# Selective state scan on one core: the contraction of the states in pairs of slots, with a ring of nine states

### Which function is being tuned?

```python
xr, gate = split(x @ W_in.T, 2)                 # 512 -> 2 x 1024
xc = silu(causal_conv(xr + t_emb, W_conv) + b_conv)
xn = layernorm(xc) * ln_g + ln_b
Bm, Cm, dt = split(xn @ W_xproj.T, 3)
Ad = 1 + 0.01 * tanh(dt @ W_dt.T + b_dt) * -tanh(A_log)
Bd = Bm * min(norm(xn), 1)
for t in range(1024):                           # h: 4 x 16 x 1024
    h = clip(h * Ad[t] + Bd[t] * xn[t], -10, 10)
    y[t] = sum over the 16 states of Cm[t] * h
out = x + ((y + D * xn) * silu(gate)) @ W_out.T
```

### What was edited?

Two slots (eight steps) are contracted one right after the other at every eighth step, where one slot was contracted at every fourth. The ring of states has nine places, numbered on through the chunks. VectorE now waits, before the clipping of every step 8m+1, until the first of the two slots that TensorE does at step 8m is complete, because that clipping overwrites the oldest of the eight states. The output has one buffer in place of two, which is stored in the chunk in which it was made. Some products of the chunks ahead and behind stand at other steps.

```diff
@@ -21,7 +21,7 @@
 PAIRS = T // 2
-RING = 8
+RING = 9
 XB = 4
@@ -38,8 +38,8 @@
 
-XR0_AT, XR1_AT, OUT_AT = (5, 6, 7, 8), (14, 15, 16, 17), (10, 11, 12, 14, 18, 19, 20, 22)
-GATE0_AT, GATE1_AT = (23, 24, 26, 27), (28, 30, 31, 31)
+XR0_AT, XR1_AT, OUT_AT = (5, 6, 7, 8), (14, 15, 16, 17), (10, 11, 12, 13, 18, 19, 20, 22)
+GATE0_AT, GATE1_AT = (23, 25, 26, 27), (28, 29, 30, 31)
 
@@ -157,7 +157,7 @@
         x_res = sb("x_res", [P, DM])
-        o_sb = [sb(f"o_sb{i}", [P, DM]) for i in range(2)]
+        o_sb = sb("o_sb", [P, DM])
 
@@ -387,11 +387,11 @@
                 k1, k2, pairs = val(k - 1), val(k + 2), val(k * PAIRS + 1)
-                stored_before = val((k - 2) * DMA)
+                stored_before, k0 = val((k - 1) * DMA), val(k)
                 by_h = [val(k * 2 + (3 + h)) for h in range(2)]
...
                 turned = val(job_a(k, A_XT) + 1) if front1 else None
-                at_back, at_prev, at_next = val((k - 2) * T), val((k - 1) * T), val((k + 4) * T)
+                at_prev, at_next = val((k - 1) * T), val((k + 4) * T)
                 if front2b:
@@ -407,21 +407,19 @@
                     sp.dma_start(x_res[:, :], x[:, bass.ds(at_prev, T), :]).then_inc(res_loaded, DMA)
-                if has(k, 2, NCH):
-                    if has(k, 3, NCH):
-                        sp.wait_ge(stored, stored_before)
-                    sp.dma_start(out[:, bass.ds(at_back, T), :], o_sb[kp][:, :]).then_inc(stored, DMA)
                 if has(k, -3, NCH - 5):
...
                     sp.dma_start(x_in[:, :], x[:, bass.ds(at_next, T), :]).then_inc(x_loaded, DMA)
+                if has(k, 1, NCH):
+                    if has(k, 2, NCH):
+                        sp.wait_ge(stored, stored_before)
+                    sp.wait_ge(out_ready, k0)
+                    sp.dma_start(out[:, bass.ds(at_prev, T), :], o_sb[:, :]).then_inc(stored, DMA)
                 if at(k, -3):
...
             chunks(sp, one)
-            sp.wait_ge(stored, DMA * (NCH - 1))
-            sp.wait_ge(out_ready, NCH)
-            sp.dma_start(out[:, S - T:S, :], o_sb[(NCH - 1) % 2][:, :]).then_inc(stored, DMA)
             sp.wait_ge(stored, DMA * NCH)
@@ -477,7 +475,7 @@
                     s = 4 * r + c
-                    mm = pe.matmul(y_ps[32 * c:32 * c + 32, :], cw[grp][:, 32 * s:32 * s + 32], g[:, t % RING, :],
+                    mm = pe.matmul(y_ps[32 * c:32 * c + 32, :], cw[grp][:, 32 * s:32 * s + 32], g[:, (k * T + t) % RING, :],
                                    start=(r == 0), stop=(r == 3), tile_position=(0, 32 * c))
@@ -661,8 +659,10 @@
                     if t == 0 and back:
+                        contract(k - 1, SLOTS - 2)
                         contract(k - 1, SLOTS - 1)
-                    if t % 4 == 0 and t > 0 and scan:
+                    if t % 8 == 0 and t > 0 and scan:
+                        contract(k, t // 4 - 2)
                         contract(k, t // 4 - 1)
@@ -679,7 +679,7 @@
                         in_quad(b_bank, b_full, x_t[k3], 0, 0, s)
-                    if t == 11 and front2b:
+                    if t == 9 and front2b:
                         to_channels(k, np_, 0)
@@ -688,7 +688,7 @@
                         in_quad(b_bank, b_full, x_t[k3], 1, 0, s)
-                    if t == 18 and front2b:
+                    if t == 20 and front2b:
                         to_channels(k, np_, 1)
@@ -745,12 +745,12 @@
 
-            def product_out(k, kp):
+            def product_out(k):
 
                 act.wait_ge(o_full, k * 3 + 3)
-                if has(k, 2, NCH):
-                    act.wait_ge(stored, (k - 1) * DMA)
-                act.activation(o_sb[kp][:, :], o_ps[:, :], ACT.Copy).then_inc(out_rows, 1)
+                if has(k, 1, NCH):
+                    act.wait_ge(stored, k * DMA)
+                act.activation(o_sb[:, :], o_ps[:, :], ACT.Copy).then_inc(out_rows, 1)
 
@@ -982,7 +982,7 @@
                 if back:
-                    product_out(k - 1, np_)
+                    product_out(k - 1)
                 if front1:
@@ -1166,12 +1166,14 @@
                         dve.wait_ge(x_bc, k * PAIRS + (t // 2 + 1))
-                    dve.scalar_tensor_tensor(out=w[:, :], in0=g[:, (t - 1) % RING, :], scalar=par[kp][:, 0, t:t + 1],
+                    dve.scalar_tensor_tensor(out=w[:, :], in0=g[:, (k * T + t - 1) % RING, :], scalar=par[kp][:, 0, t:t + 1],
                                              in1=xb[t % XB][:, :], op0=ALU.mult, op1=ALU.add).then_inc(x_used, 1)
...
                     dve.wait_ge(x_used, k * T + (t + 1))
-                    dve.tensor_scalar(g[:, t % RING, :], w[:, :], LIM, -LIM, ALU.min, ALU.max).then_inc(clipped, 1)
+                    if t % 8 == 1 and not (first and t == 1):
+                        dve.wait_ge(y_batch, k * SLOTS + t // 4 - 1)
+                    dve.tensor_scalar(g[:, (k * T + t) % RING, :], w[:, :], LIM, -LIM, ALU.min, ALU.max).then_inc(clipped, 1)
                     if has(k, 0, NCH - 3):
@@ -1215,12 +1217,12 @@
 
-            def add_x(k, kp, at_k, step):
+            def add_x(k, at_k, step):
 
...
                 pace(at_k, step)
-                pool.tensor_tensor(o_sb[kp][:, :], o_sb[kp][:, :], x_res[:, :], ALU.add).then_inc(out_ready, 1)
+                pool.tensor_tensor(o_sb[:, :], o_sb[:, :], x_res[:, :], ALU.add).then_inc(out_ready, 1)
 
@@ -1259,7 +1261,7 @@
                 if back:
-                    add_x(k - 1, np_, k, 25)
+                    add_x(k - 1, k, 25)
                 if has(k, 0, NCH - 4):
```

### Where does the old version spend its time?

How to read it: one execution, slowest core, us unless ns; L and a number is a source line. 1 busy time by engine, 2 the same in 40 slices (tenths; PEclk the granted TensorE clock), 3 DMA queues, 4 the chain that set the end, 5 groups by cost and what they waited for, 6 DMA issues and landing times.

```text
span 1484.0 us, 30338 instructions
## 1 busy us (share of the span) xinstructions
PE 1409.6 (95%) x9696; PEld 861.2 (58%) x9696; DVE 1344.6 (91%) x2540; ACT 957.9 (65%) x2407; POOL 1000.9 (67%) x955
## 2 busy tenths in 40 slices
PE   6679999999999999999999999999999999998884
PEld 6555655566566655656655666665556666654331
DVE  5599999999999999999999999999999999999993
ACT  4776677766667677666767766677776666774100
POOL 2246777777778777777787777777777777775222
PEclk8899999999999999999999999999999999999997
DMA  6333233333323233333323333332333332323300
GB/s 209 66 60 62 57 63 63 81 69 71 80 62 65 63 75 72 68 80 65 66 63 71 75 70 76 71 64 64 66 80 67 73 78 61 64 56 72 73 15 21
DMA packets 155782, 103.07 MB, mean 69 GB/s; under 512 B 74736, under 2 KB 142576, under 8 KB 155520
## 3 DMA queue, kind: packets, MB, share of 16 engines
q1 hardware_dynamic: 155648, 101.34, 31.7%
HBM read 23.71 MB, written 8.39 MB: 22 GB/s over the span
## 4 chain that ended last, share of the span: by engine, by line
PE 85%; DVE 9%; ACT 2%; issue 2%; POOL 1%; DMA 0%; POOLq 0%; SPq 0%; DVEq 0%; ACTq 0%
PE b_bank L444 23%; PE y_ps L480 15%; PE o_ps L503 15%; PE xb L465 12%; PE a_bank L444 8%; DVE w L1169 5%; PE o_ps L517 4%; DVE g L1174 3%; PE a_bank L549 2%; PE o_ps L496 2%; PE b_bank L528 1%; PE a_bank L528 1%; PE a_bank L457 1%; ACT taps L776 1%; PE o_ps L579 0%
## 5 line engine op out<-in xcount | busy, mean ns | idle before, releaser
L1169 DVE SCALAR_TENSOR_TENSOR w<-g,par,xb 128x512 f32<-128x512 f32 x1024 | 764.7, 747 | 54.3 <-PE xb L465 16.4
L1174 DVE TENSOR_SCALAR g<-w 128x512 f32<-128x512 f32 x1024 | 478.0, 467 | 25.8
L444 PEld LDWEIGHTS b_bank<-x_t,w_in_s 128*128 128x128 f32 x2944 | 349.3, 192 | 88.1 <-issue 85.7
L444 PE MATMUL b_bank<-x_t,w_in_s 128*128 128x128 f32 x2944 | 386.2, 281 | 1.7 <-ACT taps L776 0.9
L480 PE MATMUL y_ps<-g,cw 128*32 128x512 f32 x2048 | 276.6, 612 | 3.6 <-DVE g L1174 3.4
L503 PE MATMUL o_ps<-w_out_s,yg 128*128 128x512 f32 x512 | 274.6, 631 | 3.4 <-POOL yg L1214 3.4
L776 ACT ACTIVATE taps<-b_bank,vec_s 128x128 f32<-128x128 f32 x960 | 254.9, 418 | 20.7 <-PE b_bank L444 20.6
L465 PE MATMUL xb<-xs,uw 64*128 64x512 bf16 x1024 | 225.1, 436 | 19.4 <-DVE w L1169 19.3
L465 PEld LDWEIGHTS xb<-xs,uw 64*128 64x128 bf16 x1024 | 73.3, 140 | 178.2 <-issue 80.8
L1205 POOL TENSOR_TENSOR y_sum<-y_sum,d_xn 128x512 f32<-128x512 f32 x64 | 94.3, 1473 | 115.1 <-DVE w L1169 94.0
L444 PEld LDWEIGHTS a_bank<-x_t,w_in_s 128*128 128x128 f32 x1024 | 126.5, 195 | 53.0 <-issue 50.3
(11 more groups left out here) (114 smaller groups left out, 1601.8 us busy)
## 6 DMA issues: line engine op xcount, KB each, us to landing
xs<-parts SPq DMA_DIRECT2D x512, 128.0 KB
x_in<-x_d SPq DMA_DIRECT2D x32, 256.0 KB
uw<-u_turned SPq DMA_DIRECT2D x512, 4.0 KB
x_res<-x_d SPq DMA_DIRECT2D x32, 256.0 KB
out_d<-o_sb SPq DMA_DIRECT2D x32, 256.0 KB
w_in_s<-w_in_d SPq DMA_DIRECT2D x4, 512.0 KB, 7.9
w_in_s<-w_in_d SPq DMA_DIRECT2D x1, 2048.0 KB, 15.6
w_out_s<-w_out_d SPq DMA_DIRECT2D x1, 2048.0 KB, 19.6
```

What stands on the lines that cost most here:

```text
L444: mm = pe.matmul(bank[:, TOK * s:TOK * s + TOK], w_in_s[:, c, col0 + chan(jh):col0 + chan(jh) + P], src[:, c, :], start=(c == 0), stop=(c ...
L1169: dve.scalar_tensor_tensor(out=w[:, :], in0=g[:, (t - 1) % RING, :], scalar=par[kp][:, 0, t:t + 1], in1=xb[t % XB][:, :], op0=ALU.mult, op ...
L1174: dve.tensor_scalar(g[:, t % RING, :], w[:, :], LIM, -LIM, ALU.min, ALU.max).then_inc(clipped, 1)
```

### How long did it take before?

| | |
|---|---|
| time, median of 3 runs | 1484.92 us (1484.8 to 1485.35) |
| the profiled execution, its own time | 1485.92 us |
| its span in the profile | 1484.0 us |
| mean granted TensorE clock | 0.976 of full speed |
| busy: TensorE / VectorE | 1409.6 us (95%) / 1344.6 us (91%) |
| busy: ScalarE / GpSimd | 957.9 us (65%) / 1000.9 us (67%) |
| chain that ended last, by engine | TensorE 85%, VectorE 9%, ScalarE 2%, issue 2%, GpSimd 1% |
| `w`, 1024 times | 764.7 us, 747 ns each |
| `g`, 1024 times | 478.0 us, 467 ns each |
| contraction into `y_ps`, 2048 records | 276.6 us busy |

### What was predicted before the run?

TensorE was taken to bound the steady part, with VectorE about equally tight after the change. From 1484.9 us, 0.27 us times about 30 chunks saves 8 us and the end "gives 1 us back": 1478 us, 1468 to 1492 at 8 in 10.

### Faster or slower?

The edit hardly moved the run time (+0.5%).

The changed kernel takes 1492.68 us (median of 5, 1491.37 to 1493.82) against 1485.01 us of the kernel before in the same comparison: a ratio of 1.005, 95% interval [1.0035, 1.0064]. It is 7.7 us slower, where 1478 us was forecast.

A forecast was written before the change was run, and what follows sets the result against it.

The forecast's parts named there:

- TensorE bounds the kernel, and a pair of slots saves it 0.10 to 0.16 us: TensorE in the steady part: busy all 300 us; four pairs per chunk save 0.4 to 0.6 us, to about 42.5 us.
- VectorE by itself needs about 42.5 us for a chunk: VectorE without its 0.42 us stall and one of about 0.1 us: as tight as TensorE, so not all is kept.
- its chunk of 42.75 us: Likeliest chunk length after the change, within an expected 42.6 to 42.9 us, against 43.02 us before.
- The new wait stalls VectorE by 0.3 us at step 1: Clipping of step 1: slot ends near 691.7 us, clipping started at 691.41; some 0.3 us stall, partly replacing step 20's.
- steps 9, 17 and 25 have a margin of about zero or better: The new wait at the chunk's other three places: margin about zero or better.
- The price of the wait is the stall alone: VectorE's new wait: the prediction counted a stall of some 0.3 us and named no longer clippings.
- The moved products and the single output buffer hardly count: Products at other steps and one output buffer: hardly count, as the buffer has most of a chunk to be stored.
- The end gives 1 us back: End of the last chunk, where two slots are left in place of one: gives 1 us back.
- The way to the other side: Second slot streams no better, TensorE keeps 43.02 us, step 1 stall adds 0.3 us per chunk: 1494 us; slower overall 0.24.

### Why was the prediction wrong?

The main cause of the measured 1492.68 us (1485.01 before) is VectorE's new wait before the clipping of step 8m+1, for the first of the two slots that TensorE contracts at step 8m. With a tenth state in the ring, which lets the same wait stand one step later, the kernel took 1476.21 us; with the tenth state and the wait where the change has it, 1491.46 us. The 15.3 us between them are about 29 chunks of 0.53 us. In both of them the load of x for the last sum is left out; with the wait in its place that is worth no more than about 1 us (1491.46 against the changed kernel's 1492.68).

**TensorE bounds the kernel, and a pair of slots saves it 0.10 to 0.16 us.** Right. Two slots take 1.85 us where two single ones took 2 x 1.00: 0.15 us for a pair, 0.6 us for a chunk. Of these, 0.38 us came off the chunk (43.02 to 42.64) when the wait stood a step later; then VectorE was the limit. The Trainium skill, "TensorEngine Tiling (Array Packing)", Key Properties, says that a change of the tiling mode drains TensorE; the trace is in line with that, as the slot that needs no change of mode is the cheaper one by 0.15 us. How much of the 0.15 us is the change of mode no run separates.

**VectorE by itself needs about 42.5 us for a chunk.** Right, within 0.15 us. With the wait out of the way the chunk is 42.64 us, with no stall to speak of (0.02 us). The forecast of 1478 us is close to what the change gives when the wait costs nothing, but that is no merit of its sum. The sum had a part of a stall in its chunk of 42.75 us and, as written (1484.9 less 8 and less 1), comes to 1476 us, 2 us below the stated forecast. The changed kernel's chunk is 43.20 us: 0.45 us more than forecast, which in 31 chunks makes about 14 of the 14.7 us by which the time was missed.

**The new wait stalls VectorE by 0.3 us at step 1, part of which replaces the old stall at step 20, while steps 9, 17 and 25 have a margin of about zero or better.** This step failed, in its place and above all in its price. The margin at step 25 was read from the schedule before, in which VectorE had itself lost 0.46 us at steps 20 and 22. Counted from the `w` of step 0 (689.39), the slot of step 24, reckoned in that schedule as the prediction reckoned the one of step 0, ends at 34.3 us (723.34 + 0.36 + 1.0 - 1.0 - 689.39), and the clipping of step 25 starts at 34.3 as well (723.66). The change removes the two stalls, so VectorE asks at 33.8 us, and the slot lets it go on at 34.2. The slot cannot come earlier, because TensorE is held at one small product of step 16 (the selection, `a_bank` from `order_s` and `bcd`) until ScalarE has copied `d_xn` out of that bank, and has about 10 us of work from there to the slot. In the changed kernel the selection waits 0.32 us for those copies and starts 11.0 us after the `w` of step 9. In the kernel before it came at 11.4 us, 0.5 us behind the copies, and was not held. So the stall of 0.42 us went from step 20 to step 25, and all but 0.04 us of it stayed.

The place that was forecast, step 1, was the next one in line: with the copies of `d_xn` moved ahead in ScalarE's order, the selection started 10.5 us after the `w` of step 9 and step 25 was free, but a stall of 0.4 us stood at step 1, since TensorE has 10.86 us of work between the pairs of steps 24 and 0 and VectorE's eight steps take 10.4. The kernel took 1491.61 us. Whichever of the four waits comes first with no margin takes the stall, and easing one hands it to the next; only the deadline as a whole, one step later, freed all four.

**The price of the wait is the stall alone.** This was the silent part of that step, and wrong. A stall lets GpSimd's sum of output and x, which is paced by VectorE's previous instruction, start first. The clipping of step 25 takes 1.19 us in place of 0.43 and ends 0.28 us after GpSimd's sum. Against that the clippings of steps 26 and 27 are shorter than before (0.43 and 0.44 us on average against 0.61 and 0.81). Over a chunk the longer clippings make 1.60 us against 1.38. This 0.22 us, less the 0.04 us by which the stalls shrank, is the 0.18 us by which the chunk grew: 4.3 us over the 25 chunks from the fourth on. With GpSimd's sum paced a step later the clipping of step 25 took 0.43 us again, and the clipping of step 0 took 1.06: 1.63 us in all, and 1493.31 us.

The Trainium skill, "SBUF — State Buffer", Who interferes with whom, says that VectorE and GpSimd share a pair of ports as an exclusive lock, that `tensor_scalar` can run in a mode that takes this pair, and that the order of issue decides who blocks. The trace agrees in this: behind GpSimd the clipping (a `tensor_scalar`) took 1.19 us and the sum 1.28, ahead of it 0.43 and 1.52, while `w`, with one operand in PSUM, has a mean of 747 ns in both kernels.

**The moved products and the single output buffer hardly count.** Half right. The single buffer is in the kernel of 1476.21 us too, and that one is 8.6 us faster than the kernel before (1484.85 us in the same comparison), so the buffer does no harm that matters. The moved products count: with the pairs kept and the products alone put back to their old steps the kernel took 1499.64 us, 7.0 us more.

**The end gives 1 us back.** Wrong, and small: from the last `w` of the scan to the end of the span are 26.1 us in the changed kernel and 26.0 before. Behind the scan one slot is left in both kernels, as TensorE does the first slot of the last pair at 1462.0 us, before the last `w` at 1465.9. The last four chunks take 0.7 us less. Against that, 2.3 us are lost in the first three chunks (131.3 us against 129.0). They go with the wait: with ten states in the ring these chunks took 132.0 us with the wait in its place and 129.0 with the wait a step later.

**The way to the other side was given as 1494 us, with a second slot that streams no better than the first.** The time is near, the reason is not: the second slot did stream better (1.85 us for two), and the wait stalled VectorE at step 25 and not at step 1.

### What carries over to other kernels?

When a change gives one engine a new wait on another, measure its margin against the schedule that the change will make, not the one in which the waiting engine has stalls that the change takes away: a stall removed upstream comes back as a deadline asked for earlier. Where two engines are both full, saved work on one is worth nothing until the other's deadlines have room as well; here one place more in the ring, with the wait a step later, was worth 15.3 us, and freeing one wait of four next to nothing (1491.61 against 1492.68 us). And where an engine paces another whose instructions lengthen its own, keep count of their meetings over the whole period: a stall turns the order at a meeting round, and moving one of them moves the cost to the next.

### What did the runs show that was not expected?

- The length of a chunk less VectorE's stalls and longer clippings is 41.16 to 41.18 us in all seven kernels, with chunks of 42.64 to 43.45 us.
- A clipping of over 0.47 us always began while an instruction of GpSimd was running and ended 0.27 to 0.30 us after it, not 0.43. This holds for all 277 such clippings in the middle chunks of the kernel before and the changed one; for instance 730.84 against 730.56 us behind the sum with x.
- Moving one GpSimd instruction of 1.28 us by one step left the chunk within 0.03 us, although it took 0.76 us from one clipping: 0.63 us came back at the clipping of step 0, seven steps later.
